# Carrying the second part's edge records through the shifting network instead of gathering them by GpSimd

## What was changed

The parts become 776 and 824 edges a row. Records of the first part go through the table and GpSimd gathers, twelve groups of them before the loop (more only if the data need it). The second part writes no table. Its seven payload words (four harmonics; distance, count packed with source, destination) move with the edge numbers: each of the ten steps makes a predicate and copies four and three words a place by it. TensorE places all seven by one-hot matmuls, VectorE unpacks them from PSUM, and one DMA stores them as groups of the list. The first two groups' radial work and the self terms stand between the shift steps. GpSimd gathers only source rows in the loop; ScalarE zeroes the sums in two pieces. Source gathers land in another buffer (`hT`), and ScalarE issues the stores of the first linear map.

```diff
-LENS = (400, 1200)
+LENS = (776, 824)
...
-LEAD = 6
-EVEN = 8
-LEAST = EVEN + LEAD
-GROUPS = -(-(E + LEAD * G * P) // (G * P))
+LEAD = 12
+GA = -(-FIRST[1] // (G * P))
+GROUPS = GA + -(-(E - FIRST[1]) // (G * P))
...
+            def store_b(c):
+
+                sp.wait_ge(s_recb, c + 1)
+                sp.dma_start(rec_list[bass.ds(first_b + GB * c, GB), :, :].rearrange("a p f -> p a f"),
+                             rec_b[:, :, :].rearrange("p (a t) f -> p a (t f)", a=GB)).then_inc(s_lstb, 16)
+                sp.wait_ge(s_lstb, 16 * c + 16)
...
-                store(LEAST - LEAD + 2 + 2 * i + s, s, i + 3)
+                sp.wait_ge(s_rc, 4 + 2 * i + s)
+                load(4 + 2 * i + s, s)
                 sp.sem_inc(s_sp, 1)
-                next_ids(LEAST - LEAD + 4 + 2 * i + s, s)
-                sp.wait_ge(s_lst[s], 16 * i + 8 * (EVEN + 4))
-                sp.sem_inc(s_sp, 1)
-                sp.wait_ge(s_rc, EVEN + 2 + 2 * i + s)
-                load(EVEN + 2 + 2 * i + s, s)
...
+            for g in range(LEAD - 2):
+                first_records(g)
+            po.wait_ge(s_ltab[0], 16 * (-(-NXB // 2)))
+            po.wait_ge(s_ltab[1], 16 * (NXB // 2))
+            po.wait_ge(s_selfp, NBLK)
+            sources(0, 0)
+            first_records(LEAD - 2)
+            sources(1, 1)
+            first_records(LEAD - 1)
...
-            for k in range(EVEN // 2):
-                sources(2 * k, 0)
-                sources(2 * k + 1, 1)
-                if k == 0:
-                    po.wait_ge(s_rtab[1], 32)
-                next_records(k % 2, k // 2 + 1, LEAD // 2 + k // 2)
-
-            def half(i, s):
-                sources(EVEN + 2 * i + s, s)
-                next_records(s, i + 3, i + EVEN // 2 + 1)
+            po.wait_ge(s_rtab, 48)
+            po.wait_ge(s_ide, 1)
+            for g in range(LEAD - 2):
+                first_records(g)
+            po.wait_ge(s_ltab[0], 16 * (-(-NXB // 2)))
+            po.wait_ge(s_ltab[1], 16 * (NXB // 2))
+            po.wait_ge(s_selfp, NBLK)
+            sources(0, 0)
+            first_records(LEAD - 2)
+            sources(1, 1)
+            first_records(LEAD - 1)
+
+            po.wait_ge(s_ids, 1)
+            more_n = po.value_load(plan_a[0:1, 1:2], min_val=0, max_val=GA - LEAD)
+            with po.If(more_n > 0):
+                with po.Fori(0, more_n) as k:
+                    po.wait_ge(s_lst[0], 16 * k + 16 * (LEAD // 2))
+                    po.sem_inc(s_pool)
+                    nc.gpsimd.tensor_copy(ids_x[:, :], ids[:, bass.ds(G * k + G * LEAD, G)]).then_inc(s_idx, 1)
+                    po.wait_ge(s_idx, k + 1)
+                    po.sem_inc(s_pool)
+                    for t in range(G):
+                        po.indirect_dma_start(rec_x[:, REC * t:REC * t + REC], None, rec_tab,
+                                              bass.IndirectOffsetOnAxis(ids_x[:, t:t + 1], 0)).then_inc(s_recx, 16)
+            po.sem_inc(s_pool)
+            po.wait_ge(s_plan, 1)
+            loops_n = po.value_load(plan[0:1, 1:2], min_val=0, max_val=GROUPS // 2)
+            odd = po.value_load(plan[0:1, 2:3], min_val=0, max_val=1)
 
             def turn(i):
-                half(i, 0)
-                half(i, 1)
-
-            edge_loop(po, "turns_po", ahead_n, turn, s_pool)
+                sources(2 + 2 * i, 0)
+                sources(3 + 2 * i, 1)
...
-            fill_records(1)
-            act.wait_ge(s_recd[1], 1)
-            act.wait_ge(s_reca[1], 4)
-            tab = rec_tab[DUMMY + 1:E + 1, :].rearrange("(p e) f -> p (e f)", p=ROWS)
-            for lo, hi in ((0, RA), (RA, ROWS)):
-                act.dma_start(tab[lo:hi, :], big[lo:hi, rec_at[1]:attr_at[1]]).then_inc(s_rtab[1], 16)
+            act.wait_ge(s_rtab, 48)
+            nc.scalar.memzero(big[:, 0:TABLE_END]).then_inc(s_zero, 1)
...
+            act.wait_ge(s_pay, 2)
+            nc.scalar.memzero(big[:, TABLE_END:FC * AGGW]).then_inc(s_zero, 1)
...
+                    link(v.tensor_tensor(temp[:, 0:n], last, starts, ALU.subtract))
+                    link(v.tensor_scalar(pay3[:, 1, PAD:PAD + n], temp[:, 0:n], 0.0, float(2 ** 13), ALU.max, ALU.mult))
+                    dve.wait_ge(s_src[1], 32)
+                    did(v.tensor_tensor(pay3[:, 1, PAD:PAD + n], pay3[:, 1, PAD:PAD + n], src_raw[1], ALU.add))
...
                 for k in range(STEPS[q]):
-                    if q == 1 and k >= 1:
-                        add_self()
-                    if q == 1 and k >= 2 and k % 2 == 0:
-                        norm(2)
-                        dve.wait_ge(s_norm, normed[0])
                     far = 2 ** k
                     link(v.tensor_scalar(bit[:, far:w], shift[:, far:w], k, 1, ALU.logical_shift_right, ALU.bitwise_and))
                     link(v.tensor_tensor(move[:, far:w], bit[:, far:w], shift[:, far:w], ALU.mult))
+                    if q == 1:
+                        link(v.tensor_tensor(took[:, 0:w - far], move[:, far:w], shift[:, 0:w - far], ALU.is_ge))
+                        did(v.copy_predicated(pay4[:, 0:w - far, :], took[:, 0:w - far].unsqueeze(2).broadcast_to([ROWS, w - far, W4]), pay4[:, far:w, :]))
+                        did(v.copy_predicated(pay3[:, :, 0:w - far], took[:, 0:w - far].unsqueeze(1).broadcast_to([ROWS, W3, w - far]), pay3[:, :, far:w]))
                     link(v.tensor_tensor(shift[:, 0:w - far], shift[:, 0:w - far], move[:, far:w], ALU.max))
-
-                if q == 1:
-                    add_self(NXB - added[0])
+                    if q == 1:
+                        between(k, norm, add_self)
...
+                    v.scalar_tensor_tensor(out=pay4[:, :, :], in0=bit[:, 0:w].unsqueeze(2).broadcast_to([ROWS, w, W4]), scalar=0.0, in1=pay4[:, :, :],
+                                           op0=ALU.is_gt, op1=ALU.mult).then_inc(s_pay, 1)
...
+                    v.scalar_tensor_tensor(out=pay3[:, :, :], in0=bit[:, 0:w].unsqueeze(1).broadcast_to([ROWS, W3, w]), scalar=0.0, in1=pay3[:, :, :],
+                                           op0=ALU.is_gt, op1=ALU.mult).then_inc(s_pay, 1)
...
+            def placed_out(c):
+
+                dve.wait_ge(s_plp, 2 * c + 1)
+                if c >= 1:
+                    dve.wait_ge(s_lstb, 16 * c)
+                v.tensor_copy(rec_b[:, :, SH:SH + W4], ps_b4.rearrange("p f t -> p t f")).then_inc(s_plr, 1)
+                dve.wait_ge(s_plp, 2 * c + 2)
+                v.tensor_copy(packed[:, :], ps_b3[:, 1, :]).then_inc(s_plr, 1)
+                v.tensor_scalar(last_dst[:, :], ps_b3[:, 2, :], 0.0, after_last[:, 0:1], ALU.is_equal, ALU.mult).then_inc(s_plr, 1)
+                v.tensor_copy(rec_b[:, :, 0], ps_b3[:, 0, :]).then_inc(s_plr, 1)
+                dve.wait_ge(s_plr, PLR * c + 3)
+                v.tensor_single_scalar(unpacked[:, 0, :], packed[:, :], 2 ** 13 - 1, ALU.bitwise_and).then_inc(s_plr, 1)
+                v.tensor_single_scalar(unpacked[:, 1, :], packed[:, :], 13, ALU.logical_shift_right).then_inc(s_plr, 1)
+                v.scalar_tensor_tensor(out=rec_b[:, :, DST], in0=ps_b3[:, 2, :], scalar=-1.0, in1=last_dst[:, :], op0=ALU.add, op1=ALU.add).then_inc(s_plr, 1)
+                dve.wait_ge(s_plr, PLR * c + 6)
+                v.tensor_copy(rec_b[:, :, SRC], unpacked[:, 0, :]).then_inc(s_plr, 1)
+                v.tensor_copy(rec_b[:, :, CNT], unpacked[:, 1, :]).then_inc(s_plr, 1)
+                dve.wait_ge(s_plr, PLR * c + PLR)
+                dve.sem_inc(s_recb, 1)
...
-            radial(0, 0, 0, own, first=True)
-            basis(0, 0, own)
-            ids_out(1)
-            for c in range(2, len(IDS)):
-                with dve.If(groups_n > IDS[c][0] // G - 4):
-                    v.tensor_scalar(tile0_c[:, :], tile0_f[:, :], float(IDS[c][0]), None, ALU.subtract).then_inc(s_thc, 1)
-                    dve.wait_ge(s_thc, c)
-                    for q in range(2):
-                        hot_c = v.tensor_scalar(tile_hot[:, q, 0:HOT0 + IDC], tile_no[:, 0:HOT0 + IDC], tile0_c[:, q:q + 1], None, ALU.is_equal)
-                        hot_c.then_inc(s_hotid, 1)
-                    ids_out(c)
-
-            dve.sem_inc(s_ids, 1)
-            extent(0, own)
-            windows(0, 0, own)
-            one_hot_of(0, 0)
-            radial(1, 1, 0, own)
-            basis(1, 1, own)
-            dve.wait_ge(s_rtab[0], 48)
-            dve.wait_ge(s_rtab[1], 32)
-            own.did(v.memset(big[:, :], 0.0))
-            own.need(own.n)
-            start0 = before + own.n
+            own = Shared()
+
+            def between(k, norm, add_self):
+
+                if k >= 1 and k <= 6:
+                    norm(1 if k in (3, 5) else 2)
+                if k <= 7:
+                    add_self()
+                if k in (1, 3, 5, 7):
+                    add_self()
+                if k == 2:
+                    dve.wait_ge(s_wraw, 16 * NWL)
```

(161 more changed lines are left out.)

233 lines of the change are left out of this document (104 added, 129 removed).

## What the kernel has to compute

```python
h = maximum(layernorm(x), 0)
rbf = cut * sin(d * freqs) / (d * freqs)                 # cut is 0 for d > CUTOFF
weight = silu(silu(rbf @ fc_w1 / sqrt(8)) @ fc_w2 / 8) @ fc_w3 / 8
gs, gv = l1_s[edge_src], l1_v[edge_src]                  # l1 = linear map of h
msg = products of weight, gs, gv and the edge's four harmonics sh0, sh1
agg = segment_sum(msg, edge_dst) / clip(count of edges of the node, 1)
out = x + sc(h) + tanh(agg_s @ alpha_w) * lin2(agg)
```

## The kernel as it stood

| | |
|---|---|
| time, median of 3 | 697.17 us (690.76 to 698.22) |
| profiled execution: time, span | 699.22 us, 697.5 us |
| granted TensorE clock, mean | 0.803 |
| busy: PE, DVE, ACT, POOL | 440.7, 451.9, 193.9, 418.1 us |
| chain that ended last | POOL 28%, PE 21%, issue 20%, DVE 17%, ACT 7%, DMA 4% |
| record gathers ahead of the loop (L452) | x48, 60.3 us |

### Its profile

How to read it: one execution, slowest core, us unless ns; L and a number is a source line. 1 busy time by engine, 2 the same in 40 slices (tenths; PEclk the granted TensorE clock), 3 DMA queues, 4 the chain that set the end, 5 groups by cost and what they waited for, 6 DMA issues and landing times.

```text
span 697.5 us, 9026 instructions
## 1 busy us (share of the span) xinstructions
PE 440.7 (63%) x2170; PEld 345.5 (50%) x2170; DVE 451.9 (65%) x1309; ACT 193.9 (28%) x479; POOL 418.1 (60%) x442
## 2 busy tenths in 40 slices
PE   1747994454077776887756747565668755567485
PEld 0436774332056654665535535444546534555485
DVE  6888788237377777777766565656666665565445
ACT  3412667212023333333330322333022232122200
POOL 3078773407045767677777777777777777774000
PEclk9999998655578879768996886969785889767798
DMA  9941332901001111111111111111111111111024
GB/s 218 312 81 18 70 68 55 293 24 34 6 25 38 28 44 28 38 29 25 21 36 35 35 28 25 24 32 37 38 31 27 23 31 37 37 32 35 3 58 131
DMA packets 45116, 38.20 MB, mean 55 GB/s; under 512 B 21563, under 2 KB 40984, under 8 KB 44684
## 3 DMA queue, kind: packets, MB, share of 16 engines
q1 hardware_dynamic: 31564, 17.16, 10.2%
q0 software_dynamic: 12800, 13.95, 10.0%
q10 hardware_dynamic: 694, 6.43, 2.8%
HBM read 23.74 MB, written 13.63 MB: 54 GB/s over the span
## 4 chain that ended last, share of the span: by engine, by line
POOL 28%; PE 21%; issue 20%; DVE 17%; ACT 7%; DMA 4%; DVEq 2%; ACTq 0%; POOLq 0%; SPq 0%
POOL rec_st L440 16%; POOL work L445 12%; PE ps L1211 6%; PE ps L1280 3%; DVE big L1010 2%; PE ps L1200 2%; PE ps L1194 2%; ACT work L608 2%; PE ps L1191 2%; DMA rec_st<-rec_tab,ids_g 2%; DVEq L1022 1%; PE ps L1148 1%; PE ps L1151 1%; DVE work L926 1%; DVE work L768 1%
## 5 line engine op out<-in xcount | busy, mean ns | idle before, releaser
L445 POOL DMA_INDIRECT work<-l_tab,src_g x200 | 197.4, 987 | 128.3 <-DVE src_g L847 70.4
L1211 PE MATMUL ps<-work 128*128 128x144 f32 x800 | 158.2, 356 | 111.8 <-DVE big L940 59.2
L1211 PEld LDWEIGHTS ps<-work 128*128 128x128 f32 x800 | 137.5, 242 | 120.3 <-DVE big L940 65.2
L440 POOL DMA_INDIRECT rec_st<-rec_tab,ids_g x152 | 153.9, 1013 | 46.4 <-issue 45.4
L940 DVE TENSOR_TENSOR big<-big,ps 128x432 f32 x100 | 60.3, 603 | 54.4 <-PE ps L1214 39.8
L452 POOL DMA_INDIRECT rec_st<-rec_tab,ids x48 | 60.3, 1255 | 44.9 <-DVE ids L792 30.5
L1200 PE MATMUL ps<-w,work 128*128 128x256 f32 x200 | 71.9, 522 | 17.2 <-ACT work L624 17.2
L1200 PEld LDWEIGHTS ps<-w,work 128*128 128x128 f32 x200 | 49.9, 262 | 54.8 <-ACT work L624 45.9
L616 ACT ACTIVATE sinv<-frac 128x64 f32<-128x64 f32 x25 | 6.4, 256 | 224.7 <-DVE frac L859 224.7
L608 ACT ACTIVATE work<-work,recw 128x128 f32<-128x128 f32 x200 | 60.8, 389 | 8.9 <-DVEq L1047 8.9
L1194 PE MATMUL ps<-work,w 128*128 128x512 f32 x50 | 37.8, 847 | 17.2 <-ACT work L622 17.2
(11 more groups left out here) (173 smaller groups left out, 758.0 us busy)
## 6 DMA issues: line engine op xcount, KB each, us to landing
rec_tab<-big ACTq DMA_DIRECT2D x1, 4200.0 KB
work<-l_tab,src_g POOLq DMA_INDIRECT x200
base<-in_x SPq DMA_DIRECT2D x4, 768.0 KB, 9.6
l_tab<-lsb SPq DMA_DIRECT2D x12, 256.0 KB, 2.3
out_x<-base SPq DMA_DIRECT2D x6, 448.0 KB
rec_st<-rec_tab,ids_g POOLq DMA_INDIRECT x152, 2.3
big<-in_edge_attr SPq DMA_DIRECT2D x1, 2100.0 KB
rec_tab<-big ACTq DMA_DIRECT2D x1, 1400.0 KB
```

What stands on the lines that cost most here:

```text
L440: po.indirect_dma_start(rec_st[:, s, REC * t:REC * t + REC], None, rec_tab, bass.IndirectOffsetOnAxis(ids_g[:, s, t:t + 1], 0)).then_inc(s ...
L445: po.indirect_dma_start(gath[:, s, t, :], None, l1_tab, bass.IndirectOffsetOnAxis(src_g[:, s, t:t + 1], 0)).then_inc(s_gat[s], 16)
L1211: mm(ps_s[q % 2][:, c, :], msg[:, 2 * q + t, P * c:P * (c + 1)], hot[:, s, 2 * q + t, :], start=(t == 0), stop=(t == 1))
```

## Measured

The kernel now needs 5.8% more time.

The changed kernel takes 734.49 us (median of 4 runs, 731.35 to 737.29) against 694.37 us for the kernel before on the same chip (690.76 to 698.22): a ratio of 1.058, 95% interval 1.049 to 1.067. It is slower by about 40 us in these runs; in the two profiled executions, which the traces show, the spans differ by only 31.9 us (729.4 against 697.5). The profiled execution of the kernel before took 699.22 us, 4.9 more than its median, and that of the kernel after 731.35 us, 3.1 less than its median. (The 697.17 us given ahead are the median of the first three of the four runs.)

What follows compares the result with a forecast made beforehand. GpSimd's gathers were taken to bound the later loop, VectorE the stretch before it. Entering the loop 65 us later, less 57 us gained there, made it 8 us slower: 705 us predicted, range 680 to 726.

Steps and rivals of the forecast that it cites:

- a gain in the loop: Loop: without record gathers, the fifteen slow intervals between groups fall from 20.7 to 16.8 us, 57 us gained.
- the price: Before the loop, mainly on VectorE: all added and returned terms sum to entering the loop 65 us later.
- The number of groups: Loop: 25 groups were taken to stay 25.
- The predicated copies: Shift steps on VectorE: seven words over 9,200 positions, 64,500 elements at 1.18 ns, cost 76 us.
- Masks: VectorE, at the end of the shift steps before the loop: the mask costs another 8 us.
- Predicates: Shift steps on VectorE: 10 to 18 us more, entered as 14, from an int16 to 32-bit subtraction's 2.35 us for 1200.
- The longer first list and its three branches: Before the loop: list of 776 instead of 400 ends some 13 us later; its three branches cost about 5.
- The memset and the waits for the first groups' products: Before the loop: 16.1 us memset leaves VectorE; some 25 us of waits for two groups' products fold into shifting.
- the shorter second list: Before the loop: a second list of 824 instead of 1200 gives back about 20 us.
- Placing and unpacking: Before the loop: placing and unpacking cost about 10 us.
- The strongest rival named ahead: Predicated copies run nearer 0.8 ns an element, about 30 of 84 us go, kernel ends at 675 us; no own chance given.
- The other one, a 26th group: Loop: a 26th group would cost 17 us; no chance of its own given.

## Afterwards

### Why the prediction was wrong

The main cause of the measured slowdown: carrying seven words per edge through ten shift steps on VectorE and placing them by TensorE delays the loop by more than the faster loop gives back. The whole change delays the loop by 95 us and shortens it by 64.5. With carrying and placing left out, and the rest of the change kept, the loop began 104 us earlier and the kernel took 646.1 us instead of 734.5; with only the record gathers of the loop left out of the kernel before, it took 634.3 us instead of 695.3. These 95 and 64.5 us are of the two profiled executions, which lie 32 us apart; the medians lie 40 us apart, and no trace shows the other 8.

The forecast was 705 us (680 to 726), 8 us slower than before; it was 734.5. The direction was right and so was the structure of the sum: a gain in the loop against a price ahead of it. The step that failed is the price: 65 us were forecast and 95 measured.

What held:

- The loop falls to one pace of about 16.8 us a group once GpSimd issues eight gathers a group. Forecast 57 us. With only the loop's record gathers left out of the kernel before, the loop became 57.6 us shorter (16.8 us a group) and the kernel 61 us faster; in the whole change the loop became 64.5 us shorter (16.5 us a group). The 7 us between them are as much as the same loop differed from one run to another.
- The number of groups stayed 25.
- The predicated copies were priced by the one-hot of the kernel before, 1.18 ns an element: 76 us forecast, 75.7 us measured (42.9 for four words, 32.8 for three, 64,500 elements, 1.17 ns each). Masks: 8 forecast, 7.8 measured. Predicates: 14 forecast, 11.3 measured; their rate, 1.96 ns an element, came from an instruction with other types, and it was 1.2.
- The longer first list and its three branches: 18 forecast, 16.4 measured (the second list starts at 53.41 instead of 36.97).
- The memset and the waits for the first groups' products: 41 forecast as given back, 45 measured (16.1 of memset; idle time of 30.2 us between 119 and 161 in the kernel before, of which 1.6 is left).

What failed is the size of the other terms: placing was priced too low, two waits were put at nothing, and the saving of the shorter second list was put too high. The first three share one fault: they were costed as work of one engine, or as no change at all, and each is a handover between two.

- Placing and unpacking were put at 10 us. From the end of the masks to the last unpacked word it is 23.1 us, 239.94 to 263.05: VectorE stands idle 16.2 and 4.7 us while TensorE works through 112 matmul instructions in 20.4 us. The matmuls began at 241.12, when TensorE had done group 1's radial products; VectorE has nothing else to do meanwhile. The granted clock of that stretch was 0.93, so a throttled TensorE isn't the reason. This is 13 us of the miss.
- The self terms between the steps were taken as unchanged. They ran at the price of 0.35 us each as before, but VectorE waited for TensorE ahead of them for 23.2 us instead of 8.9. The self terms' products on TensorE in turn waited 68.8 us for VectorE, against 3.4: TensorE sits through each block of copies and then has its next products ready only when VectorE has come back for them. This is 14 us of the miss. TensorE's clock has a part in it. Its granted clock was 0.64 on average from 77 to 205 us, and 1.00 from 55 to 114 us in the kernel before. After 7 to 10 us of idle time behind each block it came back at half clock (0.50, its 1.2 GHz level, from 171.2 to 178 us for one), and the products for one self term after another then started 0.85 us apart. At full clock in the kernel before, 0.44 us lay between them. First the kernel after, then the kernel before:

```profile
176.09 0.64 PE L1224 MATMUL ps<-wl,hT 128*128 128x128 f32 x2
176.94 0.64 PE L1224 MATMUL ps<-wl,hT 128*128 128x128 f32 x2
...
77.09 0.39 PE L1151 MATMUL ps<-wl,hT 128*128 128x128 f32 x2
...
77.53 0.39 PE L1151 MATMUL ps<-wl,hT 128*128 128x128 f32 x2
```

  With carrying and placing left out, VectorE's waits were 12.3 us, at a granted clock of 1.00 from 77 to 127 us. With only the four-word copies left out they were 24.7 us, at 0.62 from 77 to 171 us. So the waits went with the clock and not with the amount copied. The clock was low where TensorE stood idle behind the copies, and no run has one without the other: how the 14 us divide isn't shown.
- The entry into the loop was taken as unchanged. Before, TensorE had its last radial products done at 167.1 and next waited for VectorE, which cleared the sums from 161.1 to 177.2 and entered the loop at 188.3; TensorE's own branches lay under that. Now it begins them only after the last placing matmul and issues nothing for 26.9 us. From the messages of group 0 (188.95 before, 277.90 after) to the one-hot of group 1 it took 5.5 us before and 11.8 now, and VectorE's own entry grew from 11.1 to 14.2: 9 us of the miss. With the six branches for further chunks gone, TensorE's gap was 14.0 us and the loop began 8.8 us sooner after the start of placing, though the kernel as a whole showed no clear difference (731.6 us).
- The shorter second list gave back 14 us, not 20: 3.5 ahead of the steps, 6.6 in the plain shift instructions (23.4 to 16.8), 3.7 in the edge numbers behind them.

These make 42 us. The terms that came out cheaper than forecast take about 9 from it, which leaves 33 for a measured miss of 30; the other 3 aren't laid out.

The strongest rival named ahead, that predicated copies run nearer 0.8 ns an element, fell by the same rows: 1.17. The other one, a 26th group, didn't come. A third that the trace suggests is GpSimd: its record gathers before the loop took 1,578 ns on average against 1,255 for those in the kernel before. These rows of GpSimd show one of the two longest, between two ordinary ones:

```profile
79.49 0.94 POOL L453 DMA_INDIRECT rec_st<-rec_tab,ids  x1 [0.30 <-issue]
80.74 8.57 POOL L453 DMA_INDIRECT rec_st<-rec_tab,ids  x1 [0.30 <-issue]
89.61 0.94 POOL L453 DMA_INDIRECT rec_st<-rec_tab,ids  x1 [0.30 <-issue]
```

VectorE's two predicated copies of that step run back to back from 79.60 to 87.91. The gather begins at 80.74, while the first of them runs, and ends 1.4 us behind the second. The page "SBUF — State Buffer" of the Trainium skill says, in its section "Who interferes with whom", that an instruction of VectorE with two inputs in SBUF contends with a GpSimd instruction that reads SBUF, for ports that are an exclusive lock; this gather agrees. From the start of the first gather to that of the 80th it took 153.3 us here, and 103.6 us where carrying and placing were left out. Yet with 80 of the 96 gathers left out the kernel took 734.7 us, the same as with them: the stretched gathers are off the path.

### What to carry to other kernels

Work moved off a saturated engine is free only if the engine that takes it has room in the stage where it lands: here VectorE is idle for a quarter of the loop (busy 288 of 380 us), and the work went to the stretch ahead of it, where VectorE already was the path. When the sum for such a move is made, a rate from the same profile serves well where it comes from an instruction of the same kind (76 us forecast and 75.7 measured for the copies), and less well where it doesn't (14 and 11.3 for the predicates). The handovers were where most of the miss lay: price each new A-waits-for-B-waits-for-A by itself, including what the waiting engine used to do under the cover of something that has been taken away, and the clock at which TensorE comes back when it has stood idle. And when a gain and a price sit in different stages, one kernel with the gain alone and one with the price left out say more than the change as a whole: here a loop without record gathers is worth 61 us, so a way to deliver the records had to cost less than that.

### What the runs showed of the hardware

- A condition that is false jumps over its body, and that is cheap or dear. On VectorE the six for further chunks took 0.2 us each, while three in the loop's entry, which jump over whole loop turns, cost 3.8, 4.0 and 3.4 us. In the kernel before, those three took 3.1, 3.5 and 3.2 us. The chain of waits of the kernel after shows both (start, us, what; L1067 is the branch for a chunk, L278 a loop branch):

```profile
263.95 0.06 DVEq L1067
264.01 0.13 issue
264.13 0.06 DVEq L1067
...
265.04 3.78 issue
...
269.08 4.04 issue
...
273.36 3.37 issue
```

  On TensorE, where each chunk's condition jumps over as many placing matmuls as the 112 recorded for the chunk that runs, removing the six took at least 12.9 us from its gap. The page "Runtime: NRT & Kernel Launch" of the Trainium skill says, in "Instruction fetch mechanics", that a branch to a target outside the fetched window stalls until its page has been fetched; the difference between short and long bodies agrees with that, but no run here varied the length of a body.
- A predicated copy of 32-bit words under a broadcast predicate ran at 1.17 ns an element here, whether the words lay four together (4.29 us on average) or in three planes (3.28 us), the price of the one-hot, a two-input operation that took 1.18 ns an element.
- A gather issued by GpSimd while a predicated copy ran on VectorE took up to 8.57 us here, nine times its usual 0.94 us, and outlasted two copies that ran back to back.
